# Stage B of a two-layer graph network: one expert per token through a sorted DRAM buffer, and its stage cut in three

## What was changed

The loop over B, C and E becomes three stages one behind the other, with a short table stage after the first.

- B: norm, hidden layer, Gelu and logits of every group, the logits now as plain float32 products. VectorE picks the expert, TensorE counts the tokens ahead of each one with the same expert, and GpSimd scatters the normalised rows to that place in a DRAM buffer (four indirect DMAs a group).
- Table: from the counts, the expert and the rows of each of 72 blocks of 128 rows.
- S: 18 batches of four blocks. The rows are loaded back, the hidden layer is computed a second time, and each block is multiplied with the one expert whose weights a DMA copies into a slot; the result is stored to a second DRAM buffer.
- C: GpSimd gathers the rows back by token (four indirect DMAs a group), VectorE adds them with their probability, and layer 1's graph block and the norm E follow in a loop with a lookahead of one group. Normalising is on ScalarE in B, C and E; the mean over nodes is a float32 product.

```diff
+BATCHES = (TILES + EXPERTS + PER - 1) // PER
+BLOCKS = BATCHES * PER
+ROWS_OF = TOKENS // P
+STRIDE = TOKENS + P
+REGION = EXPERTS * STRIDE + (BLOCKS - TILES) * P
...
+        ROWS_IN = nc.dram_tensor("rows_in", (REGION, D), F32)
+        ROWS_OUT = nc.dram_tensor("rows_out", (BLOCKS * P, D), F32)
...
+            sp.wait_ge(T["tails"], 1)
...
+            for e in range(EXPERTS):
+                sp.dma_start(ROWS_IN[bass.ds(ends[e], P), :], ZERO).then_inc(cleared, 16)
+            sp.wait_ge(cleared, (EXPERTS + 1) * 16)
+            sp.wait_ge(scattered, TILES * 16)
+            sp.wait_ge(T["table"], 1)
...
+            def s_load(q):
+                rows = block_numbers(q, 1, REGION // P - 1)
+                reached(sp, S["xT"], q.n - 1)
+                for t in range(PER):
+                    sp.dma_start(S_X[q.parity][:, t], block_rows(ROWS_IN, rows[t])).then_inc(s_rows[q.parity], 16)
+            def s_fetch(q):
+                experts = block_numbers(q, 0, EXPERTS - 1)
+                for t in range(PER):
+                    reached(sp, S["y"], q.tile(t) - 3)
+                    sp.dma_start(S_W[t], WEXP[:, bass.ds(experts[t], 1), :].rearrange("p a b -> p (a b)")).then_inc(s_weights[t], 16)
+            saved = ROWS_OUT.rearrange("(b p) d -> p b d", p=P)
+            def s_save(q):
+                sp.wait_ge(S["out"], q.n + 1)
+                sp.dma_start(saved[:, bass.ds(q.n * PER, PER), :], S_Y[q.parity]).then_inc(s_store[q.parity], 16)
+            def s_body(q):
+                if q.plus(1).live():
+                    s_load(q.plus(1))
+                if q.live():
+                    s_fetch(q)
+                if q.plus(-1).live():
+                    s_save(q.plus(-1))
+            s_load(Batch(0, 0))
+            over_groups(sp, s_body, 3, 1, Batch)
...
+            def b_scatter(g):
+                pool.wait_ge(B["pos"], g.n + 1)
+                for t in range(PER):
+                    n = g.tile(t)
+                    nc.gpsimd.indirect_dma_start(out=ROWS_IN[:, :], out_offset=bass.IndirectOffsetOnAxis(ap=POS[:, n:n + 1], axis=0),
+                                                 in_=XN3[:, n, :], in_offset=None).then_inc(scattered, 16)
+            for n in range(1, 3):
+                ln_power(Group(0, n), "B", B)
+            for n in range(GROUPS):
+                if n + 3 < GROUPS:
+                    ln_power(Group(0, n + 3), "B", B)
+                b_scatter(Group(0, n))
+            def c_gather(g):
+                reached(pool, C["x2"], g.n - 1)
+                for t in range(PER):
+                    n = g.tile(t)
+                    nc.gpsimd.indirect_dma_start(out=C_Y[g.parity][:, t], out_offset=None, in_=ROWS_OUT[:, :],
+                                                 in_offset=bass.IndirectOffsetOnAxis(ap=POS[:, n:n + 1], axis=0)).then_inc(gathered[g.parity], 16)
+            for j in range(2):
+                pool.wait_ge(s_store[j], BATCHES // 2 * 16)
+            pool.wait_ge(T["places"], 1)
+            c_gather(Group(0, 0))
+            c_gather(Group(0, 1))
+            for n in range(GROUPS + 2):
+                if 2 <= n:
+                    ln_power(Group(0, n - 2), "E", E)
+                if n < GROUPS:
+                    ln_power(Group(0, n), "C", C)
+                if n + 2 < GROUPS:
+                    c_gather(Group(0, n + 2))
...
+            def ln_normalise(dst, src, k, at, sems):
+                act.wait_ge(sems["nb"], at)
+                for t in range(PER):
+                    last = nc.scalar.activation(dst(t), src(t), ACT.Identity, bias=NORM[k]["nb"][:, t:t + 1], scale=NORM[k]["rs"][:, t:t + 1])
+                last.then_inc(sems["xn"], 1)
...
+                reached(act, B["logits"], g.n)
                 nc.scalar.activation(B_H[:, c], PS[:, 5 + c % 2, :], ACT.Gelu, bias=FB1[:, c:c + 1], scale=UNSCALE).then_inc(B["gelu"], 1)
...
+            def s_gelu(q, c):
+                act.wait_ge(S["h"], q.n * CH + c + 1)
+                reached(act, S["h_lo"], q.n * CH - CH + c + 1)
+                nc.scalar.activation(S_H[:, c], PS[:, 1 + c, :], ACT.Gelu, bias=FB1[:, c:c + 1], scale=UNSCALE).then_inc(S["gelu"], 1)
+                act.wait_ge(S["gelu"], q.n * CH + c + 1)
+                reached(act, S["y"], q.tile(-PER))
+                nc.scalar.activation(S_HH[q.parity][:, c], S_H[:, c], ACT.Copy).then_inc(S["h_hi"], 1)
...
+            def c_body(g):
                 if g.live():
+                    c_x_hi(g)
+                if g.plus(-2).live():
+                    e_x_hi(g.plus(-2))
+                if g.live():
+                    c_h_hi(g)
+                if g.plus(-1).live():
+                    e_norm(g.plus(-1))
+                if g.plus(1).live():
+                    c_norm(g.plus(1))
...
+            def b_pick(g):
+                lg = LOGITS[:, bass.ds(g.n * PER, PER), :]
+                oh = ONEHOT[g.parity]
                 dve.wait_ge(B["logits"], g.n + 1)
+                nc.vector.tensor_tensor(lg, PS[:, 1, 0:PER * EXPERTS].rearrange("p (a b) -> p a b", b=EXPERTS),
+                                        BGB[:, :].unsqueeze(1).broadcast_to(wide), ALU.add).then_inc(B["lg"], 1)
+                dve.wait_ge(prep_done, 4)
                 dve.wait_ge(B["lg"], g.n + 1)
+                b_step(g, 1, nc.vector.tensor_reduce(LOGIT_MAX[:, :, 0], lg, AX.X, ALU.max))
+                b_step(g, 2, nc.vector.tensor_tensor(MARK, lg, LOGIT_MAX.broadcast_to(wide), ALU.is_ge))
+                b_step(g, 3, nc.vector.tensor_tensor(MARK, MARK, RIOTA[:, :].unsqueeze(1).broadcast_to(wide), ALU.mult))
+                b_step(g, 4, nc.vector.tensor_reduce(FIRST[:, :, 0], MARK, AX.X, ALU.max))
+                nc.vector.tensor_tensor(oh[:, 1:], MARK, FIRST.broadcast_to(wide), ALU.is_equal).then_inc(B["onehot"], 1)
+                dve.wait_ge(B["onehot"], g.n + 2)
+                reached(dve, B["rank"], g.n)
+                with nc.allow_low_precision("whole numbers up to 512"):
+                    nc.vector.tensor_reduce(ONEHOT[1 - g.parity][:, 0], oh.rearrange("p t e -> p e t"), AX.X, ALU.add)
+            def b_place(g):
+                dve.wait_ge(B["rank"], g.n + 1)
+                b_step(g, 5, nc.vector.tensor_tensor(PLACE, ONEHOT[g.parity][:, 1:], PS[:, 7, 0:PER * EXPERTS].rearrange("p (a b) -> p a b", b=EXPERTS), ALU.mult))
+                at = bass.ds(g.n * PER, PER)
+                b_step(g, 6, nc.vector.tensor_reduce(PLACES[:, at], PLACE, AX.X, ALU.add))
+                nc.vector.tensor_copy(POS[:, at], PLACES[:, at]).then_inc(B["pos"], 1)
+            def b_body(g):
+                if g.live():
+                    b_pick(g)
+                if g.plus(2).live():
+                    b_xlo(g.plus(2))
+                if g.plus(3).live():
+                    b_stats(g.plus(3))
+                if g.live():
+                    b_place(g)
+                if g.plus(3).live():
+                    ln_shift("B", g.n + 4, B)
...
+            def s_hlo(q, c):
+                dve.wait_ge(S["h_hi"], q.n * CH + c + 1)
+                nc.vector.tensor_tensor(S_HL[q.parity][:, c], S_H[:, c], S_HH[q.parity][:, c], ALU.subtract).then_inc(S["h_lo"], 1)
+            def s_out(q):
+                dve.wait_ge(S["y"], q.tile(PER))
+                reached(dve, s_store[q.parity], q.half * 16)
+                nc.vector.tensor_scalar(S_Y[q.parity].rearrange("p a b -> p (a b)"), PS[:, 5 + q.parity, :], UNSCALE, None, ALU.mult).then_inc(S["out"], 1)
...
+            def c_add(g):
+                dve.wait_ge(T["prob"], 1)
+                dve.wait_ge(gathered[g.parity], (g.half + 1) * PER * 16)
+                reached(dve, C["xn"], g.n)
+                for t in range(PER):
+                    xt = x_tile(g)(t)
+                    last = nc.vector.scalar_tensor_tensor(xt, C_Y[g.parity][:, t], PROB[:, bass.ds(g.n * PER + t, 1)], xt, ALU.mult, ALU.add)
+                last.then_inc(C["x2"], 1)
+            def c_stats(g):
+                dve.drain()
+                ln_stats(g, "C", C)
...
+            def c_body(g):
+                if g.plus(-1).live():
+                    c_out(g.plus(-1))
                 if g.live():
+                    c_xlo(g)
+                if g.plus(-1).live():
+                    e_stats(g.plus(-1))
+                if g.plus(-2).live():
+                    e_xlo(g.plus(-2))
                 if g.live():
+                    c_hlo(g)
+                if g.plus(-1).live():
+                    ln_shift("E", g.n, E)
+                if g.plus(1).live():
+                    c_add(g.plus(1))
+                    c_stats(g.plus(1))
+                    ln_shift("C", g.n + 2, C)
...
             def b_logits(g):
-                pe.wait_ge(B["h_lo"], g.n * CH + CH)
-                hh, hl = B_HH[g.parity], B_HL[g.parity]
+                pe.wait_ge(B["gelu"], g.n * CH + CH)
+                reached(pe, B["lg"], g.n)
                 for t in range(PER):
```

(232 more changed lines are left out.)

438 lines of the change are left out of this document (164 added, 274 removed).

## What the kernel has to compute

```python
# x: 128 graphs x 64 nodes x 128 features = 8192 tokens; 8 experts; HID = 512
def _L0_ffn_ref(x, W1, b1, Wg, bg, Wd, bd):
    H = gelu(xf @ W1 + b1)                          # 8192 x 512
    probs = softmax(H @ Wg + bg); assign = argmax(probs)
    for e in range(8):
        y = H @ Wd[e] + bd[e]                       # 512 -> 128
        out = out + where(assign == e, probs[:, e:e + 1] * y, 0.0)

x = x + _L0_gnn_ref(_layernorm(x), adj, ...)        # stage A
x = x + _L0_ffn_ref(_layernorm(x), ...)             # stage B
x = x + _L1_gnn_ref(_layernorm(x), adj, ...)        # stage C
x = x + _L1_ffn_ref(_layernorm(x), ...)             # stages E, R and D: norm, routing by graph, experts
```

## Baseline

| | busy, us | share of the span | instructions |
|---|---|---|---|
| TensorE matmuls (PE) | 861.8 | 89% | 8460 |
| TensorE weight loads (PEld) | 524.2 | 54% | 8460 |
| VectorE (DVE) | 740.6 | 77% | 2566 |
| ScalarE (ACT) | 389.5 | 40% | 815 |
| GpSimd (POOL) | 253.7 | 26% | 273 |

### Its profile

The page is one execution under the profiler, slowest core; times in us unless marked ns, Lnnn a source line. Parts: engine busy times, 40 slices in busy tenths (PEclk is TensorE's granted clock), DMA queues, the critical chain, the costliest instruction groups (busy, mean ns, idle before and its releaser), DMA issues. The chain is left out here.

```text
span 964.3 us, 25261 instructions
## 1 busy us (share of the span) xinstructions
PE 861.8 (89%) x8460; PEld 524.2 (54%) x8460; DVE 740.6 (77%) x2566; ACT 389.5 (40%) x815; POOL 253.7 (26%) x273
## 2 busy tenths in 40 slices
PE   2899999996999999999999999999993388988883
PEld 1566666663444544444444444444441387878873
DVE  4788888866578888888889888888876456776763
ACT  2677777775212333123331232222301245545543
POOL 3565665651001010110101011010001004544444
PEclk9899999996999999999999999999995599999998
DMA  3811111000000000000000000000000367888872
GB/s 96 216 35 33 33 33 33 17 2 1 1 1 1 1 2 1 0 0 0 0 0 0 0 0 0 0 0 0 0 1 0 130 263 286 303 313 314 306 275 80
DMA packets 63156, 66.92 MB, mean 69 GB/s; under 512 B 13660, under 2 KB 38148, under 8 KB 63112
## 3 DMA queue, kind: packets, MB, share of 16 engines
q1 hardware_dynamic: 62144, 65.55, 19.5%
q10 hardware_dynamic: 968, 0.79, 0.2%
HBM read 11.80 MB, written 4.19 MB: 17 GB/s over the span
## 5 line engine op out<-in xcount | busy, mean ns | idle before, releaser
L1303 PE MATMUL PS<-WEXP,WORK 128*128 128x512 f16 x1536 | 348.3, 384 | 0.0
L474 POOL TENSOR_TENSOR WORK<-WORK,NEGH 128x4 f32<-128x4 f32 (+1 forms) x144 | 115.2, 803 | 608.8 <-DVE WORK L803 533.5
L1303 PEld LDWEIGHTS PS<-WEXP,WORK 128*128 128x128 f16 x1536 | 146.4, 99 | 198.1 <-issue 35.1
L665 ACT ACTIVATE WORK<-PS,FB 128x512 f32<-128x512 f32 x64 | 43.4, 678 | 155.0 <-PE PS L1188 155.0
L966 DVE SCALAR_TENSOR_TENSOR WORK<-PS,WORK 128x128 f32<-128x128 f32 x384 | 104.6, 342 | 0.0
L808 DVE TENSOR_SCALAR WORK<-X,WORK 128x128 f32 (+1 forms) x256 | 71.8, 344 | 3.2 <-POOL WORK L474 3.0
L742 ACT ACTIVATE PS<-PS 128x512 f32<-128x512 f32 x64 | 37.7, 589 | 90.2 <-PE PS L1188 90.2
L1142 DVE TENSOR_TENSOR WORK<-PS,WORK 128x512 f16<-128x512 f32 x64 | 44.0, 688 | 39.1 <-ACT WORK L744 38.7
L1397 PE MATMUL PS<-CHOSEN,EBIAS 128*128 (+1 forms) x192 | 43.4, 281 | 29.6 <-DMA WEXP<-WEXP 20.0
L797 DVE BATCH_NORM_STATS2 WORK<-X 128x6 f32 (+1 forms) x256 | 55.4, 279 | 12.3 <-DMA WORK<-adj 10.8
L966 DVE SCALAR_TENSOR_TENSOR WORK<-PS,WORK,X 128x128 f32<-128x128 f32 x64 | 22.5, 351 | 49.9 <-PE PS L1303 48.9
(11 more groups left out here) (240 smaller groups left out, 2277.4 us busy)
## 6 DMA issues: line engine op xcount, KB each, us to landing
WEXP<-WEXP SPq DMA_DIRECT2D x96, 256.0 KB, 2.3
WORK<-WEXP SPq DMA_DIRECT2D x48, 256.0 KB, 2.3
SLOT<-WEXP SPq DMA_DIRECT2D x48, 256.0 KB, 2.3
X<-x SPq DMA_DIRECT2D x16, 256.0 KB, 2.8
out<-WORK SPq DMA_DIRECT2D x16, 256.0 KB, 2.4
WORK<-adj SPq DMA_DIRECT2D x32, 64.0 KB, 2.6
XN<-L_ffn_Wd SPq DMA_DIRECT2D x4, 512.0 KB, 6.4
XN<-L_ffn_W SPq DMA_DIRECT2D x1, 1024.0 KB, 7.5
```

What stands on the lines that cost most here:

```text
L474: nc.gpsimd.tensor_tensor(dst, src, NEGH[:, 0:k], ALU.pow).then_inc(s_out, 1)
L665: nc.scalar.activation(B_H[:, c], PS[:, 5 + c % 2, :], ACT.Gelu, bias=FB1[:, c:c + 1], scale=UNSCALE).then_inc(B["gelu"], 1)
L1303: last = nc.tensor.matmul(y[k], lhs[:, c, s], WEXP[:, 2 * c + k, w * PIECE:(w + 1) * PIECE], start=False, stop=(c == CH - 1 and lhs is hl))
```

## Expected

Chains through several engines, not TensorE, were to pace each of three loops: 138 + 4 + 22 + 153 + 8 + 192 = 517 us against 488, 29 us longer, hence about 995 us, range 930 to 1065.

## On the chip

Run time went up by 14.6%.

The changed kernel took 1107.7 us (median of four, 1098.51 to 1108.82) against 965.9 us: a ratio of 1.146, 95% interval 1.139 to 1.153, so 142 us slower, outside the range given. The profiled execution is the lowest of the four, 1098.51 us, with a span of 1096.7 us.

A forecast was written before the change was run, and what follows sets the result against it.

The forecast's parts named there:

- 517 us for the new stages: Sum for B, table, S and C: 138 + 4 + 22 + 153 + 8 + 192 us, 29 us longer than the old loop.
- The 488: Old loop over B, C and E, bound by TensorE: sixteen groups at 30.5 us, 488 us.
- a round trip: 8.5 us: Stage S: rows load only after the batch before last is stored; 8.5 us a batch, 153 us for eighteen.
- I take 12 us: Stage C: VectorE about 9.5 us a group, the way through other engines partly covered; 12 us taken, 192 us.
- at full clock: Stage B: a group's 16 float32 logits products estimated at 4.5 us at full clock, within 8.6 us a group.
- 138 us and 4 to fill: Stage B: groups of 8.6 us, paced by Gelu's one buffer waiting for the logits; 138 us, and 4 to fill.
- the table, the first loads and the first blocks: Between B and S: table, first loads and the first blocks' hidden layer, about 22 us, nothing overlapped.
- a granted clock of 0.50: Stage C: TensorE, mostly idle, may get the clock of 0.50; allowed for in taking 12 us a group.
- The indirect DMAs, named as the unknown: Scatters in B and gathers in C: no row to price them, could be slower than assumed.
- the first gather at 8: Start of stage C: the first gather takes 8 us.

## Looking back

### Why the prediction was wrong

**The main cause.** The change takes seven eighths of the experts' products away, but most of the time is then set by two serial chains that the cut into three loops brings with it, and both come from the order in which one engine issues its work. With the rows of each batch of the middle stage loaded two batches ahead, and nothing else changed, the kernel took 1029.9 us instead of 1107.7. With the next group's adding and statistics put ahead of this group's low part on VectorE in the last stage, it took 1052.5 us. With both, 973.2 us, against 965.9 us before the change: of the 142 us lost, 134 are these two. A batch of the middle stage then took 7.0 us and a group of the last 11.1, less than the 8.5 and 12 forecast, and this made up for the first stage, which stayed longer than forecast.

**Direction: right, but in part by luck.** The forecast set 517 us for the new stages against 488 us for the loop of before. Measured, the stages took 656 us and the loop 523. The 488 count sixteen groups at TensorE's pace; those took 481 us, and the filling and emptying of the loop, some 43 us more, was left out. Against 523 us the forecast's own 517 would have meant a slightly faster kernel.

**Mechanism: right in two stages of three.** The forecast had each loop paced by a chain through several engines and not by TensorE. TensorE was busy 73% of the time in the middle stage and 49% in the last, and the three runs under the main cause show the chains. In the first stage it was busy 156 of 175 us, and once the stage was filled it hardly waited.

**The step that failed most: "a round trip: 8.5 us" for a batch of the middle stage.** The sentence named the right wait, that rows are loaded only behind a store. It then added some 2.7 us for the round trip to the 5.8 us of ScalarE, without adding up the trip, and TensorE's work stood nowhere in it: 8.5 us busy a batch at the clock of 0.80, and 6.8 at 1.00. It took 11.9 us a batch: copy out 0.69, the store's issue and the reading of four block numbers 1.3 to 2.0 us, four load issues 1.95, landing 1.8, and then the transposes and experts, 6.0. That is 3.4 us more in each of eighteen batches, 61 us. DMA traffic was not the limit: with the load taken ahead the same bytes moved at 240 GB/s instead of 137.

**The second step: "I take 12 us" for a group of the last stage.** VectorE's own work was priced well. The parts named (three sets at 1.13, two evictions at 0.69, statistics 3.2 and a wait of 1.01) add up to 9.0 us rather than 9.5, 8.0 of them work; it was busy 122 us in sixteen groups, 7.6 us each. The way back to it through the other engines was taken as partly covered, and it was not: VectorE's program put the next group's adding, statistics and shift behind the last step of this group, so that nearly the whole way of one group, 14.5 us, stood in a row. That is 2.5 us more in each of sixteen groups, 40 us. Reordered, a group took 11.1 us.

**The third step: "at full clock" in the first stage.** 138 us and 4 to fill were forecast, from groups of 8.6 us with the logits' products at full clock, and 175 were measured, 33 more. A group took 10.0 us on average: 8.5 us in one at a granted clock of 1.00, and 12.25 in one at 0.57 with the same instructions, TensorE busy in 12.02 of them. The logits' products took 3.7 us at the clock of 1.00, less than the 4.5 estimated, so the clock is what the term lacked. The average is 1.4 us over the forecast in each of sixteen groups, 22 us; the other 11 are the filling and emptying of the stage. No run changed this stage, so why its clock fell is open. For the table, the first loads and the first blocks 22 us were forecast; the table took 11, and what the middle stage took beyond eighteen batches is 7.

**The clock.** The forecast allowed for a granted clock of 0.50 (1.2 GHz) in the last stage, and it was 0.50 there. Extra matmuls in TensorE's idle time lifted it to 0.74 and saved 15 us. From this the full clock would be worth 30 us, an estimate, which is less than the 55 us of the order. In the middle stage the granted clock was 0.80 while TensorE waited 3 to 4 us a batch for rows, and 1.00 once it did not wait; 1.7 us a batch came back that way. The Trainium skill, in "TensorE: Matmul & The Clock Gate", section "HAM oscillation — how this bites in real kernels", describes a matmul loop that waits for a DMA in each pass and so runs its next matmuls at the lower clock; this trace agrees, 0.80 with the wait and 1.00 without.

**The indirect DMAs, named as the unknown, were harmless.** 64 scatters and 64 gathers kept GpSimd 0.97 us each, 124 us in all, beside the other engines' work; only for the first gathers did VectorE wait, 9.6 us once; the forecast had put the first gather at 8.

**The range.** 930 to 1065 us put the upper end at 70 us above the forecast. The three steps were worth 61, 40 and 33 us, all on the same side. The first two were made in the same way, by pricing a chain near its busiest engine; the third took the clock as full.

### What to carry to other kernels

Before pricing a loop that has been cut out of a larger one, write down one engine's program order for two passes and add up the way from a step to the same step of the next pass; the pace is that sum unless the order lets the passes overlap, and here two changes of order were worth 134 us with no work taken away. A load that stands in one queue behind a store inherits everything the store waits for; the remedy is the one in the Trainium skill's "DMA: Bandwidth & Descriptors", section "Rules for kernel authors", to issue early and wait late, and here one batch more of lookahead was worth 78 us. Work saved on the busiest engine is worth at most the distance to the next limit, and an engine that is left waiting may also lose its clock, as TensorE did in the middle stage (0.80, and 1.00 once it did not wait).

### What was not expected of the hardware

- In the first stage TensorE showed 156 us busy of 175 and yet a mean granted clock of 0.70; in one group it was busy 12.02 of 12.25 us at 0.57. Most of its instructions there are the two passes of float32 products with eight columns (307 from 280 to 380 us, 286 ns each); the 128x512 float16 matmuls among them had a mean of 601 ns, against 383 ns in the loop before. The 32 instructions of a group's logits took 3.7 us at the clock of 1.00 and 7.0 in the group at 0.57. Busy in the page alone does not tell that the clock is up. No run here changed this stage, so what brought its clock down is open.
- DMAs whose address comes from a register cost SyncE about half a microsecond each to issue (four row loads in 1.93 to 1.95 us), and 64 KB landed a median of 1.8 us after its issue, so that four small loads in a row spent a little more in issue than one needed to land.
- An indirect DMA of 128 rows of 512 bytes held GpSimd for 0.95 us with 0.30 us between two, and the scatters landed 2.2 us after issue.
